# Quantile searches from a sample's bracket, and four moves in the second attention and the expert stage

## The chip, the cores and the metric

The kernel runs on one core of a Trainium2 chip. The core has a matrix engine (TensorE, PE in the profile; its weight loads are the row PEld), a vector engine (VectorE, DVE), an activation engine (ScalarE, ACT), a general engine (GpSimd, POOL) and an engine that only issues DMAs and waits (SyncE, SP). Each runs its own instruction list in order, and they wait for one another by semaphores. The metric is device microseconds of one execution.

## The reference

Two blocks act on 4096 tokens (64 batches of 64) of width 128. Only what the change touches is kept:

```python
x = x + xattn0(layernorm(x), ctx, ctx, mask)      # 16 heads, inner width 64 per head
# quantised feed-forward: both products take an int8-rounded input
amax = max(quantile(abs(h), 0.995), 1e-5)         # one number over ALL of h
q = clip(round(h * 127 / amax), -128, 127) * amax / 127
h1 = q @ ternary(w1).T                            # [4096, 512], then exact gelu
x = x + quantised(gelu(h1)) @ ternary(w2).T       # a second quantile, over 4096 x 512
x = x + xattn1(layernorm(x), ctx, ctx)            # 16 heads of width 8, no mask
# router: the best 2 of 8 experts per token, silu(x w1) * (x w3) @ w2, weighted sum
x = x + experts(x)
```

## The kernel before

Tokens are held as 32 tiles of 128 rows. The stages follow one another: attention 0 in 32 steps; a search for the first quantile (`quantile(0)`, L973 to L1124); the first product in 8 groups of four tiles; a search for the second quantile (`quantile(1)`); the second product in 8 groups; attention 1 in steps t = -3 to 39 (`tiles_deep`, L338), each of which handles several tiles at different depths; and then 40 pairs of expert slots, 28 for the tokens of tiles 0 to 23 and 12 for tiles 24 to 31.

**The search.** While attention 0 and the first product run, DVE keeps the eight largest values of each row piece as candidates (`cand`). `search` (L981) then finds the wanted order statistic bit by bit: each round compares all candidates of a partition with a trial number (L993), PE adds the 128 counts with a matrix of ones (`all_sum`, L1509), and DVE sets or leaves the bit (L996, L998). There are 17 such rounds in the first search (31 bits less the low 14) and 18 in the second (less the low 13); one more count and a "near" step, which sorts out the few candidates that are left (L1006 to L1031), end it. If a test at the end fails, a branch goes through all the data instead (`search_all`, L1033). In the second search PE does the key and value products of attention 1 (`kv1`, L1511) between the rounds, one per round, 16 in all; ACT copies their results out (L697, L698).

**Attention 1.** In each step PE makes the scores of tile t in two rounds of 32-row pieces (L1607; the second waits for the first, as both write the same banks), DVE takes the maximum and subtracts it (L1194, L1197), ACT takes the exponential (L778), PE transposes (L1444), and so on. POOL normalises a tile (L514), adds a bias (L516), builds the masked keys for four heads a piece (`keys1`, L485), and raises a variance to a power (L524). From step 20 on POOL also scatters finished rows to HBM for the experts, one indirect DMA per row half and tile (`scatter_row`, L552), as many per step as `scattered_by` says: one a step from 20, three from 29, four from 32, 48 in all for tiles 0 to 23. The weights of the experts are split into a high part (ACT, L784, at t = 28 and 29) and a low part (POOL, L530, at t = 30 and 31). Routing goes in batches of 8 tiles: DVE picks experts (`choose`, L1248), PE ranks (`rank`, L1590), ACT copies the ranks, DVE turns them into places (`place`, L1276) and, once per phase, into tables of slots (`tables`, L1290).

**Pairs.** SP loads the rows of a pair (L378) after all 48 scatters have landed and the table is ready; PE transposes, multiplies by the expert's weights (L1683 to L1685), ACT applies silu (L803), DVE gates (L1338) and scales the result (L1347), POOL scatters it (`scatter_part`, L563). At most four results may wait for POOL. Batch 3 (tiles 24 to 31) is ranked by PE within pair 0, placed and tabled by DVE in pair 1, and its 16 row scatters stand in POOL's list behind the scatters of pairs 0 to 3, four behind each. After the pairs SP loads the parts, DVE adds them to x, SP stores.

Of the kernel before, what the change touches and what calls it, by code (L numbers as in the profile page):

```python
# [7 lines left out]
P = 128  # L8
# [4 lines left out]
QH = HEADS // 4  # L13
DKV0 = 64
# [12 lines left out]
W = GRP * P  # L27

# [28 lines left out]
TABLE = BITS + 3 * len(LOW_BITS)  # L57


def bit_table():  # L60


    p = np.arange(P)
    cols = [np.full(P, 1 << k) for k in range(BITS - 1, -1, -1)]
    for low in LOW_BITS:
        cols += [np.full(P, (1 << low) - 1), p << (low - 7), p >> (14 - low)]
    return np.stack(cols, 1).astype(np.int32)
# [22 lines left out]
def build(nc, a, out):  # L90
# [26 lines left out]
    with ctx:  # L117
# [34 lines left out]
        hmask = sb("hmask", [P, QH])  # L152
# [4 lines left out]
        tbits = sb("tbits", [P, 4], i32)  # L157
        CANDS = TOK // P * HC * 8
# [49 lines left out]
        km = [cs[:, QH * P * r:QH * P * (r + 1)].rearrange("p (j n) -> p j n", j=QH) for r in range(2)]  # L208
# [114 lines left out]
        def _(sp):  # L323
# [9 lines left out]
            for dst, src in ((w1f, a["w1T"]), (w2f.rearrange("p (c d) -> p c d", c=HC), a["w2T"].rearrange("(c p) d -> p c d", p=P)),  # L333
                             (lng[:, :], a["lng"]), (lnb[:, :], a["lnb"]), (bit_i[:, :], a["bit_i"]), (bit_f[:, :], a["bit_f"])):
                sp.dma_start(dst, src).then_inc(sem("ffn_in"), 16)
# [18 lines left out]
            sp.wait_ge(sem("constants_set"), 3)  # L354
# [3 lines left out]
            sp.dma_start(ctxT[:, :], a["ctxT"]).then_inc(sem("ctx_again"), 16)  # L358
# [6 lines left out]
            sp.dma_start(w2e.rearrange("p (e c d) -> p e c d", e=EXP, c=FC), a["we2"].rearrange("e (c p) d -> p e c d", p=P)).then_inc(sem("we_in"), 16)  # L365
# [46 lines left out]
        def _(pool):  # L412
            nc.gpsimd.memset(mhalf[:, :], -0.5).then_inc(sem("constants_set"), 1)
            nc.gpsimd.memset(ones[:, :], 1.0).then_inc(sem("constants_set"), 1)
            nc.gpsimd.memset(filler[:, :], 1.0).then_inc(sem("constants_set"), 1)
            pool.wait_ge(sem("constants_set"), 1)
# [64 lines left out]
            pool.wait_ge(sem("ffn_in"), 16 * 6)  # L481
            tiles(pool, rows0, TILES + 3)
            def keys1(t, r):

                nc.gpsimd.tensor_tensor(km[r], k_all[:, ds(t * P, P)].unsqueeze(1).to_broadcast([P, QH, P]),  # L485
                                        hmask[:, :].unsqueeze(2).to_broadcast([P, QH, P]), ALU.mult).then_inc(sem("km_ready"), 1)

# [17 lines left out]
            def heads1(t, r):  # L505
# [11 lines left out]
                if has(t) and has(t, 2):  # L517

                    pool.wait_ge(sem("s1_psum"), 4 * t + 4)
                    keys1(t + 2, r)  # L520
# [4 lines left out]
                if TILES - 2 <= t < TILES:  # L525

                    n = t - (TILES - 2)
                    pool.wait_ge(sem("w_high"), n + 1)
                    cols = slice(EXP * FF * n, EXP * FF * (n + 1))
# [35 lines left out]

            for p in range(ALL):
# [7 lines left out]
        def _(act):  # L574
# [31 lines left out]
            def weight_sums():  # L606

                act.wait_ge(sem("ffn_in"), 16 * 6)
# [43 lines left out]
            act.wait_ge(sem("constants_set"), 3)  # L652
# [37 lines left out]

            act.wait_ge(sem("cand1"), GROUPS)
# [46 lines left out]
            def step1(t, r):  # L738
# [40 lines left out]
                if TILES - 4 <= t < TILES - 2:  # L779

                    act.wait_ge(sem("we_in"), 16 * 3)
                    n = t - (TILES - 4)
                    cols = slice(EXP * FF * n, EXP * FF * (n + 1))
# [11 lines left out]

            high(0)
            top_exp(3)
            for p in range(ALL + 1):
# [12 lines left out]
                if p == 0:  # L811
                    copy_ranks(3, 5)
# [3 lines left out]
        def _(dve):  # L816
# [87 lines left out]

            def ternary_weights():

                dve.wait_ge(sem("wabs_total"), 1)
                for n, (wf, wq) in enumerate(((w1f, w1q[:, :]), (w2f, w2q[:, :, :].rearrange("p c d -> p (c d)")))):
# [7 lines left out]
            def step0(t, q):  # L916
# [28 lines left out]
                if has(t, -4) and not (isinstance(t, int) and t == TILES + 2):  # L945
                    largest0(t - 4)
                if waiting:
# [33 lines left out]
            def search(data, rank, turn):  # L981

                n = data.shape[1]
                low = LOW_BITS[turn]
                high = BITS - low
                mask, upper, lower = (bit_i[:, BITS + 3 * turn + k:BITS + 3 * turn + k + 1] for k in range(3))
                link(nc.vector.memset(tb, 0))
                link(nc.vector.memset(step, 0))

                link(nc.vector.tensor_reduce(col[:, 44:45], data.rearrange("p (s n) -> p s n", n=8)[:, :, 7], AX.X, ALU.max))  # L990
                link(nc.vector.tensor_copy(trial, bit_i[:, 0:1]))
                for k in range(high):
                    all_sum(nc.vector.tensor_scalar(scr[:, 0:n], data, trial.bitcast(fp32), None, ALU.is_ge, ALU.add, accum_out=cnt),  # L993
                            lambda: (link(nc.vector.tensor_tensor(tb, tb, step, ALU.bitwise_or)),
                                     link(nc.vector.tensor_tensor(pre, tb, bit_i[:, k + 1:k + 2], ALU.bitwise_or))))
                    link(nc.vector.tensor_scalar(step, total, float(rank), bit_f[:, k:k + 1], ALU.is_ge, ALU.mult))  # L996
                    if k + 1 < high:
                        link(nc.vector.tensor_tensor(trial, pre, step, ALU.bitwise_or))  # L998
                link(nc.vector.tensor_tensor(tb, tb, step, ALU.bitwise_or))
# [767 lines left out]
```

## Time and profile before

| | us |
|---|---|
| runs | 1000.59, 1004.60, 1004.86 |
| median | 1004.6 |
| profiled execution, its own time | 1000.93 |
| its span, first to last instruction | 999.1 |

The profile's page gives the busy share of the span: PE 77%, DVE 68%, ACT 49%, POOL 45%. Its mean granted TensorE clock is 0.861 of full speed. A share over the whole span says little here, as each stage has another limit; the stage is read first, then the wait that ends last in it.

### The profile page before, as it was taken

How to read it: one execution, taken by the hardware profiler on the slowest of the kernel's cores; microseconds unless marked ns; L12 is line 12 of the kernel's file. 1: busy time of each engine (PE TensorE's matmuls, PEld its weight loads, DVE VectorE, ACT ScalarE, POOL GpSimd, SP SyncE). 2: the span in 40 equal slices, each digit the busy share in tenths (PEclk: the TensorE clock that was granted, in tenths of full speed). 3: DMA queues.
4: the chain of work that ended last, by engine and by line, in shares of the span. 5: the costliest groups of instructions: out<-in, count | busy, mean ns of one | idle time of the engine just before them, and what ended most of it. 6: DMA issues, size and time to landing. Idle time of an engine off the chain costs nothing.

```text
span 999.1 us, 19085 instructions
## 1 busy us (share of the span) xinstructions
PE 770.6 (77%) x6067; PEld 574.0 (57%) x6069; DVE 678.7 (68%) x1754; ACT 493.7 (49%) x941; POOL 445.6 (45%) x519
## 2 busy tenths in 40 slices
PE   5699999999999997235673369999996306789992
PEld 5577777777777775212251236766674205678772
DVE  2867777777777777767888677788867414334463
ACT  2465566556655654007730757888856102334440
POOL 0535554555455545100000056555856761775563
PEclk9899999999999999557876559999957557989996
DMA  9622232222322100200002010000000111232274
GB/s 239 151 59 58 58 74 71 57 57 73 69 57 57 31 4 1 85 0 0 1 0 84 1 42 3 1 2 3 15 13 17 44 51 47 76 85 81 68 201 126
DMA packets 77161, 54.00 MB, mean 54 GB/s; under 512 B 10363, under 2 KB 73086, under 8 KB 76704
## 3 DMA queue, kind: packets, MB, share of 16 engines
q1 hardware_dynamic: 72480, 44.53, 17.7%
q0 software_dynamic: 4608, 8.54, 2.6%
q8 instruction: 40, 0.66, 0.3%
q14 instruction: 33, 0.27, 0.1%
HBM read 23.50 MB, written 30.59 MB: 54 GB/s over the span
## 4 chain that ended last, share of the span: by engine, by line
PE 56%; DVE 15%; issue 11%; POOL 7%; ACT 7%; DMA 3%; SPq 1%; DVEq 0%; POOLq 0%; ACTq 0%
PE ps L1457 6%; PE ps L1416 6%; PE ps L1444 5%; PE ps L1402 4%; POOL rows L552 4%; PE ps L1403 3%; PE ps L1404 3%; PE ps L1434 3%; PE ps L1433 3%; PE ps L1435 3%; PE ps L1607 2%; DVE cs L993 2%; PE ps L1707 2%; PE ps L1509 2%; PE ps L1683 1%
## 5 line engine op out<-in xcount | busy, mean ns | idle before, releaser
L563 POOL DMA_INDIRECT parts<-h x80 | 79.8, 997 | 67.0 <-DVE h L1347 49.7
L458 POOL TENSOR_TENSOR sm<-sm,sinv 128x1024 f32<-128x1024 f32 x32 | 60.9, 1904 | 92.1 <-DVE sinv L955 92.1
L903 DVE COPY ctxT<-ps 64x1024 f32<-64x1024 f32 x64 | 78.5, 1227 | 33.5 <-PE ps L1435 32.9
L485 POOL TENSOR_TENSOR cs<-h,hmask 128x512 f32<-128x512 f32 x32 | 33.1, 1036 | 151.8 <-DVE col L1120 145.7
L597 ACT COPY wide<-ps 128x512 f32<-128x512 f32 x128 | 75.1, 587 | 49.1 <-PE ps L1404 44.6
L455 POOL TENSOR_TENSOR sm<-sm,smx 128x1024 f32<-128x1024 f32 x32 | 60.9, 1904 | 79.2 <-DVE smx L935 79.2
L604 ACT COPY ctxT<-ps 64x1024 f32<-64x1024 f32 x64 | 64.4, 1006 | 48.7 <-PE ps L1435 44.7
L1402 PE MATMUL ps<-x_high,split_a 128*128 (+1 forms) x256 | 82.3, 321 | 6.6 <-ACT xnT L591 4.9
L1322 DVE TENSOR_TENSOR cl_ring<-ps,ch_ring 128x256 fp32r<-128x256 f32 x40 | 17.0, 424 | 93.9 <-ACT ch_ring L794 93.9
L1444 PE MATMUL ps<-ident,sm 128*128 128x128 f32 x512 | 74.3, 293 | 4.3 <-POOL sm L458 3.1
L1403 PE MATMUL ps<-x_low,split_a 128*128 (+1 forms) x256 | 73.3, 286 | 0.0
L1404 PE MATMUL ps<-x_high,split_b 128*128 (+1 forms) x256 | 72.9, 285 | 0.0
L552 POOL DMA_INDIRECT rows<-wide,slot x64 | 64.3, 1005 | 18.0 <-issue 17.3
L1457 PE MATMUL ps<-ctxT,pT 128*64 128x128 f32 x1024 | 71.0, 283 | 1.1 <-ACT pT L626 1.1
L1444 PEld LDWEIGHTS ps<-ident,sm 128*128 128x128 f32 x512 | 62.8, 151 | 8.1 <-POOL sm L458 4.1
L803 ACT ACTIVATE sm<-ps 128x512 f32<-128x512 f32 x40 | 23.9, 598 | 80.4 <-PE ps L1685 80.4
L1416 PE MATMUL ps<-wide,xnT 128*64 128x512 f32 x256 | 62.0, 605 | 0.0
L1457 PEld LDWEIGHTS ps<-ctxT,pT 128*64 128x64 f32 x1024 | 56.2, 139 | 10.0 <-ACT pT L626 2.2
L1402 PEld LDWEIGHTS ps<-x_high,split_a 128*128 128x128 f32 x256 | 49.7, 194 | 19.7 <-ACT wide L597 8.2
L1509 PE MATMUL ps<-cnt,ones_r 128*128 128x2 f32 x45 | 15.6, 347 | 55.9 <-DVE cs L993 40.7
L931 DVE TENSOR_TENSOR sm<-ps,absb 128x512 f32<-128x512 f32 x64 | 41.2, 686 | 23.0 <-PE ps L1416 22.9
L1194 DVE TENSOR_REDUCE smx<-ps 128x16 f32<-128x1024 f32 x32 | 39.1, 1222 | 26.0 <-PE ps L1607 26.0
(263 smaller groups left out, 2157.9 us busy)
## 6 DMA issues: line engine op xcount, KB each, us to landing
rows<-filler SPq DMA_DIRECT2D x28, 660.0 KB, 5.6
h<-rows SPq DMA_DIRECT2D x80, 66.0 KB, 1.9
cs<-parts SPq DMA_DIRECT2D x8, 512.0 KB, 4.9
ctxT<-in_ctxT SPq DMA_DIRECT2D x2, 1024.0 KB, 10.0
ctxT<-in_ctxT SPq DMA_DIRECT2D x1, 2048.0 KB, 7.5
ctxT<-in_we SPq DMA_DIRECT2D x2, 1024.0 KB, 6.5
out<-x_sb SPq DMA_DIRECT2D x8, 256.0 KB, 2.7
parts<-h POOLq DMA_INDIRECT x80, 2.3
```

Source lines behind the costliest of these rows:

```text
L455: nc.gpsimd.tensor_tensor(s3, s3, bc(smx, r), ALU.subtract).then_inc(sem("shifted"), 1)
L552: nc.gpsimd.indirect_dma_start(xs[:, :], bass.IndirectOffsetOnAxis(ap=slot[:, k, t:t + 1], axis=0), row[k][:, t, :], None, bounds_check=RO ...
L563: nc.gpsimd.indirect_dma_start(ybuf[:, :], bass.IndirectOffsetOnAxis(ap=xt[:, 2 * x8 + j, D:D + 1].bitcast(i32), axis=0), y[:, 2 * q + j, ...
L597: nc.scalar.copy(u_sb[:, q // 2, h:h + 2, :].rearrange("p h k -> p (h k)"), u_bank(t, k)).then_inc(sem("u_ready"), 1)
L604: nc.scalar.copy(vp[64 * s:64 * s + 64, r, b, :], v_ps[64 * b:64 * b + 64, :]).then_inc(sem("v_act"), 1)
L903: nc.vector.tensor_copy(vp[64 * s:64 * s + 64, r, b, :], v_ps[64 * b:64 * b + 64, :]).then_inc(sem("v_dve"), 1)
L1402: mm(dst, mTh[:, h, :], ctxh[:, cols], start=True, stop=False)
L1403: mm(dst, mTh[:, h, :], ctxl[:, cols], start=False, stop=False)
L1404: ins = mm(dst, mTl[:, h, :], ctxh[:, cols], start=False, stop=True)
L1416: ins = mm(ps[64 * b:64 * b + 64, s, :], xnT[:, 64 * b:64 * b + 64], u_sb[:, q // 2, HALF * s:HALF * s + HALF, k:k + 64], start=True, stop ...
L1444: ins = nc.tensor.transpose(pT_ps[:, P * c:P * c + P], sm[:, r, P * c:P * c + P], ident[:, :])
L1457: ins = mm(o_ps[64 * b:64 * b + 64, 0:D], pT[:, c, 64 * b:64 * b + 64], vp[:, r, b, D * c:D * c + D], start=(c == 0), stop=(c == HALF - 1))
```

## The change

- **Searches.** DVE takes the 15th and 16th largest of 192 candidates of each partition (`sample`), in step 28 of attention 0 and before the last group of the first product. PE averages them over the partitions, for the second search ACT applies gelu to the mean, and `bracket` makes a window of 2^20 units in the last place around it. `search` starts with bit 19: 6 and 7 rounds. Its steps are now sums of floating-point numbers instead of bit operations. Two more tests send a value outside of the window to `search_all`.
- **Key and value products.** Two of the 16 come ahead of the rounds, two behind each of the first two rounds, one behind each other round, and four within the near step.
- **Scores.** Up to step 19 the masked keys are built for eight heads a piece, and PE makes the scores in one round of 64-row pieces.
- **Weight split.** ACT's part is cut in four and stands in steps -3 to 0, POOL's is cut in eight and stands in steps 2 to 9.
- **Row scatters.** Two a step from step 20, three from 28, four from 33.
- **Batch 3** is ranked, copied and placed before pair 0; its table is made in pairs 2 to 4, a third in each; its first eight row scatters stand ahead of pair 0's scatter, the other eight one behind every second pair.

```diff
+SPAN_BITS = 20
+SAMPLE = 192
+STEPS = [SPAN_BITS - low + 4 for low in LOW_BITS]
+KV_AT = (4, 6, 7, 8, 9, 10, 11, 12)
+KV_NEAR = (14, 15, 16, 16)
...
+                first, slots = (0, HALF) if t < NARROW else (HALF, QH)
...
-                if TILES - 2 <= t < TILES:
+                if 2 <= t < 10:
-                    n = t - (TILES - 2)
-                    cols = slice(EXP * FF * n, EXP * FF * (n + 1))
+                    n = t - 2
+                    pool.wait_ge(sem("w_high"), n // 2 + 1)
+                    cols = slice(W * n, W * (n + 1))
...
-                return min(max(0, t - 20) + 2 * max(0, t - 29) + max(0, t - 32), 2 * PHASES[0][1])
+                return sum(min(2 * BATCH, rate * max(0, t - first)) for first, rate in ((20, 2), (28, 3), (33, 4)))
...
+            late_rows(0, 8)
             for p in range(ALL):
                 scatter_part(p)
-                if p < 4:
-                    for n in range(4 * p, 4 * p + 4):
-                        scatter_row(PHASES[1][0] + n // 2, n % 2)
+                if p % 2:
+                    late_rows(8 + p // 2, 9 + p // 2)
...
-                if TILES - 4 <= t < TILES - 2:
-                    act.wait_ge(sem("we_in"), 16 * 3)
+                if t < 1:
+                    act.wait_ge(sem("we_in"), 16 * 2)
+                    n = t + 3
...
+            top_exp(3)
+            copy_ranks(3, 5)
             high(0)
-            top_exp(3)
...
+            def sample(part):
+                n = scr[:, HID:HID + SAMPLE]
+                link(nc.vector.max(col[:, 12:20], part))
+                link(nc.vector.scalar_tensor_tensor(n, part, col[:, 19:20], part, ALU.is_lt, ALU.mult))
+                nc.vector.max(col[:, 22:30], n).then_inc(sem("dve_quantile"), 1)
+            def bracket(turn):
...
+                link(nc.vector.scalar_tensor_tensor(base.bitcast(fp32), ulp, -(2.0 ** (SPAN_BITS - 24)), guess, ALU.mult, ALU.add))
...
-                high = BITS - low
+                high = SPAN_BITS - LOW_BITS[turn]
...
-                    link(nc.vector.tensor_scalar(step, total, float(rank), bit_f[:, k:k + 1], ALU.is_ge, ALU.mult))
+                    link(nc.vector.tensor_scalar(more, total, float(rank), size[k], ALU.is_ge, ALU.mult))
...
             for part in range(3):
                 choose(3, part)
+            place(3)
...
-                if p == 1:
-                    place(3)
-                    tables(1)
+                if 2 <= p < 5:
+                    tables(1, p - 2)
...
-                for k in range(BITS - LOW_BITS[turn] + 1):
+                for k in range(SPAN_BITS - LOW_BITS[turn] + 1):
                     all_sum()
-                    if turn == 1 and k < KV:
-                        kv1(k)
+                    if turn == 1:
+                        products_until(KV_AT[k])
...
+            products_until(2)
             quantile(1)
...
-                    for v in range(2):
+                    rounds, slots = (1, HALF) if t < NARROW else (2, QH)
+                    for v in range(rounds):
...
-            pe.wait_ge(sem("w_split"), 2)
+            rank(3, 5)
+            pe.wait_ge(sem("w_split"), 8)
+            pe.wait_ge(sem("late_in"), 16 * 2)
```

## Rows read from the trace of the kernel before

**Rows 1.** Windows view: stretch, length, busy PE PEld DVE ACT POOL, PEclk, DMA share, GB/s.
```profile
456.20:491.20 35.00, 21.39 (x94) 7.49 (x96) 29.93 (x144) 33.23 (x58) 0.00 (x0) 0.92 0.00 1
491.20:555.20 64.00, 34.05 (x126) 22.22 (x126) 50.90 (x158) 13.13 (x34) 0.00 (x0) 0.70 0.10 33
588.60:690.60 102.00, 94.80 (x1225) 66.78 (x1225) 79.31 (x189) 78.17 (x204) 59.90 (x82) 0.92 0.05 12
690.60:737.50 46.90, 43.67 (x518) 33.26 (x516) 39.22 (x103) 33.10 (x91) 32.52 (x42) 0.83 0.04 12
737.50:784.60 47.10, 28.78 (x346) 22.29 (x345) 34.99 (x99) 25.42 (x65) 29.74 (x25) 0.72 0.07 21
784.60:819.40 34.80, 5.66 (x19) 4.01 (x19) 6.87 (x30) 2.88 (x12) 27.18 (x29) 0.50 0.15 51
```
**Rows 2.** Source view of L996, once a round: first search, then second.
```profile
L996 DVE TENSOR_SCALAR tbits<-ps,bit_f x17: 217/218/220, 412.4 to 435.9; 128x1 int32<-128x1 f32 x17
...
L996 DVE TENSOR_SCALAR tbits<-ps,bit_f x18: 217/219/220, 495.1 to 532.7; 128x1 int32<-128x1 f32 x18
```
**Rows 3.** Chain of waits in the second search: start, us, what.
```profile
494.94 1.06 PE ps L1520 x4
496.00 0.85 PE ps L1522 x2
...
539.31 3.79 PE ps L1533 x4
```
**Rows 4.** Windows view in the second search, columns as in rows 1.
```profile
498.00:502.00 4.00, 4.00 (x14) 2.59 (x13) 3.31 (x11) 1.30 (x4) 0.00 (x0) 0.50 0.00 2
504.00:508.00 4.00, 2.17 (x14) 1.37 (x13) 3.61 (x11) 1.62 (x5) 0.00 (x0) 1.00 0.00 0
```
**Rows 5.** Chain of waits in attention 1, two steps that follow each other.
```profile
653.21 1.11 PE ps L1444 x8
...
658.05 1.11 PE ps L1444 x8
```
**Rows 6.** Three steps (windows), POOL's keys (source), a 128x1024 operation of POOL (page).
```profile
651.30:665.85 14.55, 14.06 (x199) 10.15 (x195) 11.66 (x27) 12.29 (x34) 8.42 (x13) 1.00 0.01 2
...
L485 POOL TENSOR_TENSOR cs<-h,hmask x32: 1029/1036/1048, 555.3 to 747.0; 128x512 f32<-128x512 f32 x32
...
L458 POOL TENSOR_TENSOR sm<-sm,sinv 128x1024 f32<-128x1024 f32 x32 | 60.9, 1904 | 92.1 <-DVE sinv L955 92.1
```
**Rows 7.** Timeline of attention 1: maxima of two steps; weight split and DVE beside it.
```profile
731.75 1.22 DVE L1194 TENSOR_REDUCE smx<-ps 128x16 f32<-128x1024 f32 x1 [2.07 <-PE ps L1607]
739.90 1.22 DVE L1194 TENSOR_REDUCE smx<-ps 128x16 f32<-128x1024 f32 x1 [1.18 <-PE ps L1607]
...
748.09 1.88 ACT L784 CAST split_cd<-ctxT 128x2048 fp32r<-128x2048 f32 x1
...
756.90 4.50 POOL L530 TENSOR_TENSOR w_low<-ctxT,split_cd 128x2048 fp32r<-128x2048 f32 x1
...
758.69 2.79 DVE L1255 TENSOR_TENSOR absb<-absb 128x64 f32<-128x64 f32 x1
761.52 0.22 DVE L1256 TENSOR_TENSOR absb<-absb,rconst 128x64 f32<-128x64 f32 x1
```
**Rows 8.** Timeline of POOL at the end of attention 1: a power, scatters.
```profile
784.61 0.60 POOL L524 TENSOR_TENSOR absb<-absb,mhalf 128x1 f32<-128x1 f32 x1 [0.47 <-DVE absb L1216]
...
818.45 0.97 POOL L552 DMA_INDIRECT rows<-wide,slot  x1 [0.31 <-issue]
```
**Rows 9.** Silu of all pairs and of 24 undisturbed ones (source); batch 3 on DVE (timeline).
```profile
L803 ACT ACTIVATE sm<-ps x40: 597/597/605, 829.5 to 975.6; 128x512 f32<-128x512 f32 x40
...
L803 ACT ACTIVATE sm<-ps x24: 597/597/605, 890.1 to 964.6; 128x512 f32<-128x512 f32 x24
...
835.54 0.22 DVE L1279 TENSOR_TENSOR absb<-absb,rconst 128x64 f32<-128x64 f32 x1
...
841.70 0.17 DVE L1311 TENSOR_SCALAR tab_row<-absb 1x24 int32<-1x24 f32 x1
```

More of the change, by code:

```diff
@@ L157, in build @@
         tbits = sb("tbits", [P, 4], i32)
+        step_c = sb("step_c", [P, sum(STEPS)])
+        steps_f = sb("steps_f", [P, max(STEPS)])
+        mean_w = sb("mean_w", [P, P])
         CANDS = TOK // P * HC * 8
@@ L946, in step0 @@
                     largest0(t - 4)
+                if isinstance(t, int) and t == TILES - 4:
+                    dve.wait_ge(sem("cand0"), SAMPLE // 8)
+                    sample(cand[:, 0:SAMPLE])
                 if waiting:
@@ L983, in search @@
                 n = data.shape[1]
-                low = LOW_BITS[turn]
-                high = BITS - low
-                mask, upper, lower = (bit_i[:, BITS + 3 * turn + k:BITS + 3 * turn + k + 1] for k in range(3))
-                link(nc.vector.memset(tb, 0))
-                link(nc.vector.memset(step, 0))
+                high = SPAN_BITS - LOW_BITS[turn]
+                size = [steps_f[:, k:k + 1] for k in range(STEPS[turn])]
+                base, probe, more, ahead = (v.bitcast(fp32) for v in (tb, trial, step, pre))
@@ L997, in search @@
                     if k + 1 < high:
-                        link(nc.vector.tensor_tensor(trial, pre, step, ALU.bitwise_or))
-                link(nc.vector.tensor_tensor(tb, tb, step, ALU.bitwise_or))
-                link(nc.vector.tensor_tensor(trial, tb, mask, ALU.bitwise_or))
-                most = trial.bitcast(fp32)
-                all_sum(nc.vector.tensor_scalar(scr[:, 0:n], data, most, None, ALU.is_gt, ALU.add, accum_out=cnt))
+                        link(nc.vector.tensor_tensor(probe, ahead, more, ALU.add))
@@ L1004, in search @@
+                link(nc.vector.tensor_tensor(base, base, more, ALU.add))
+                link(nc.vector.tensor_tensor(probe, base, size[high - 1], ALU.add))
+                all_sum(nc.vector.tensor_scalar(scr[:, 0:n], data, probe, None, ALU.is_ge, ALU.add, accum_out=cnt))
                 link(nc.vector.tensor_scalar(col[:, 47:48], total, -1.0, float(rank), ALU.mult, ALU.add))
-                link(nc.vector.scalar_tensor_tensor(scr[:, 0:n], data, most, data, ALU.is_le, ALU.mult))
+                link(nc.vector.scalar_tensor_tensor(scr[:, 0:n], data, probe, data, ALU.is_lt, ALU.mult))
@@ L1134, in first_product @@
                     nc.vector.tensor_scalar(q16[:, n, :], q16[:, n, :], QMAX, QMIN, ALU.min, ALU.max).then_inc(sem("q0_ready"), 1)
+                if isinstance(g, int) and g == GROUPS - 1:
+                    dve.wait_ge(sem("cand1"), g)
+                    sample(cand[:, 0:4 * SAMPLE].rearrange("p (k n) -> p k n", n=4 * HC * 8)[:, :, 3 * HC * 8:])
                 if has_group(g):
@@ L1149, in _ @@
             dve.wait_ge(sem("cand1_gelu"), 1)
+            bracket(1)
+            dve.wait_ge(sem("cand1_gelu"), 2)
             quantile(cand[:, :], wide[:, :], TOK * HID, GELU_LEAST, 1)
@@ L1231, in step1 @@
                     place(2)
-                    tables(0)
+                    for part in range(3):
+                        tables(0, part)
             dve.wait_ge(sem("w1_in"), 16 * 11)
@@ L1569, in _ @@
             groups_deep(pe, first_product)
+            pe.wait_ge(sem("dve_quantile"), 3)
+            pe.wait_ge(sem("hid_ready"), GROUPS * HC)
+            for k in range(2):
+                ins = mm(ps[:, 0, 0:1], mean_w[:, :], col[:, 28 + k:29 + k], start=(k == 0), stop=(k == 1))
+            ins.then_inc(sem("wabs_total"), 1)
+            products_until(2)
             quantile(1)
```

150 lines of the change are left out of this document (94 added, 56 removed).

## The prediction, made before the changed kernel ran

> **What bounds the kernel now.** The windows are read first, one for each stage [rows 1], then in each the wait that ends last. In the first product DVE has no slack (29.93 of 35.0 us busy, the rest the group hand-over). In a search nobody is full: DVE, PE and DVE again take turns, so the stage lasts rounds times stride [rows 2]. In the second search the chain of waits [rows 3] puts the key and value products on that path too: a round's sum cannot start before the product ahead of it in PE's list is through. Attention 1 up to step 19 has PE at 94.80 of 102.0 us; its loop is seen in the chain, where the transposes of two successive steps stand 4.84 us apart [rows 5], with ACT at 12.29 and POOL at 8.42 us in three steps [rows 6]. From step 20 POOL comes near: 32.52 of 46.9 us. At the end POOL alone holds the stage: 27.18 of 34.8 us, while PE has 5.66 and the granted clock is 0.50 [rows 1]. The pairs have an undisturbed stride and stalls on top of it [rows 9].
>
> **Part 1, the first search.** L996 runs 17 times from 412.4 to 435.9 us [rows 2]: 16 strides of 1.469. From 17 rounds to 6 is 11 fewer: −16.2. Added ahead of the ternary weights, where DVE is on the path, are the copy of the mean and five chained one-column operations, each at most 0.22 as L996 is [rows 2]: +1.2. Two tests more, less the set-up that is dropped: +0.4. The sample itself (three short operations, about 1.1 us on DVE) stands in step 28 of attention 0; I take it as hidden there, else +1.1. Sum −14.6 (−15.5 to −13).
>
> **Part 2, the second search.** 18 rounds from 495.1 to 532.7 [rows 2] are 17 strides of 2.212; 11 fewer are −24.3. The stride is longer than in the first search as each round also carries a product. The sample adds 1.2 on DVE where DVE is the bound [rows 1]. The bracket costs nothing: it runs while ACT applies gelu to the candidates; without that cover it is +1.1. The 16 products are still there. One lasts 1.06 + 0.85 = 1.91 us in the chain [rows 3]; that is at the half clock, as PE is granted 0.50 at 498 to 502 with 4.00 of 4.00 busy, and 1.00 at 504 to 508 with the same 14 products in 2.17 [rows 4]. At full clock one is thus about 1.0. Rounds 0 and 1 now carry two each and the near step four, all on the path, less what DVE's own work beside them covers. Eight of those at 1.0 are 8.0, of which I let DVE's own work cover four fifths (it is busy 3.61 of 4.00 at 504 to 508 [rows 4]): +1.5. All at half clock are 15.3; with half of it covered, +8. Below nothing: the near matmuls took 3.79 at half clock [rows 3]; PE kept busier could run them at full clock, a gain of up to 1.9, so −0.7 net. I keep +1.5, as the clock was 1.00 in the later rounds. With the test +0.2: −21.4 (−23.6 to −14.5).
>
> **Part 3, attention 1.** *Scores.* One round in place of two saves PE its wait between them, about 0.4 us a step. PE's scores are not in the loop of 4.84 us [rows 5], which goes from ACT's exponential over the transposes; so nothing, but for the first step, −0.5. POOL pays: its keys go from 128x512 at 1.04 us to 128x1024, for which the nearest row is 1.90 [rows 6]: +0.87. *Low parts.* POOL's subtract over 2048 columns takes 4.50 [rows 7], a quarter of it 1.13. A step of POOL is 8.42/3 = 2.81 [rows 6]; in steps 2 to 9 it becomes 2.81 + 0.87 + 1.13 = 4.81, against a stride of 4.85. That is hidden only if nothing else slips, so +1.5 (0 to +4). *High parts.* ACT's casts, 1.88 per 2048 columns [rows 7], come in steps −3 to 0, where the pipeline fills: 0 (to +0.5). *Scatters.* 26 of them stand between 784.6 and 818.5 us with three powers of 0.60 [rows 8]: (34.8 − 1.8)/26 = 1.27 each. The new plan issues one more a step in steps 20 to 27: POOL 32.52/8 = 4.07 [rows 1] becomes 5.34 of a stride of 5.86: hidden, +2.5 for slips (0 to +8). By POOL's last powers it then has 17 left instead of 26: 9 x 1.28 = −11.5. *The end.* ACT's two casts leave steps 28 and 29, where strides were long: −2.0. L1255, which took 2.79 us and ended with POOL's subtract, where its neighbour L1256 took 0.22 [rows 7], gets that back: −2.6. SP has one small load more, in a queue with slack: 0. Sum −0.5 + 1.5 + 2.5 − 11.5 − 2.0 − 2.6 = −12.6 (−18 to 0).
>
> That L1255 ends as POOL's subtract ends is what the Trainium skill says of the two engines ("GPSIMD Engine Reference", § 8. Key points): POOL shares its SBUF interfaces with VectorE, and they collide when a VectorE instruction is in a 2-port mode or has two SBUF inputs. The trace agrees (2.79 against 0.22), and the rule speaks against the change: eight pieces of a subtract now run beside DVE's full steps, and if each held DVE for its whole 1.13 us, steps 2 to 9 would lose 9 us, an estimate, instead of the 1.5 above.
>
> **Part 4, the pairs.** The silu runs 40 times from 829.5 to 975.6 us, 146.1; in 24 undisturbed pairs the stride is (964.6 − 890.1)/23 = 3.24 [rows 9], and 39 such strides are 126.4. The other 19.7 us are stalls: batch 3's place and table hold DVE for 6.3 us in pair 1 (835.5 to 841.9 [rows 9]), and 16 row scatters at 1.27, 20.3 us, stand in POOL's list behind pairs 0 to 3, where only four results may wait. After: 126.4, plus 0.7 at the start, 1.3 at the end and 1.0 for the table's thirds: 129.4, or −16.7 (−18 to −6). What hides the moved work: place(3) needs some 10 us of short operations, while POOL issues its last 17 scatters (21.6 us) of phase 0, which pair 0 waits for. The first eight late rows (10.2 us) run while pair 0's rows are loaded and multiplied. The other eight stand one behind every second pair, 0.64 a pair; a pair's own two scatters at 1.27 are 2.55: POOL has 3.19 of 3.24. New waits: PE's ranking of batch 3 is ahead of pair 0, with `w_split`, the loads and the first turned rows queued behind it; all of these are later than the ranking, unless DVE's choice of batch 3 is late.
>
> **The sum.** −14.6 − 21.4 − 12.6 − 16.7 = −65.3. The profiled execution took 1000.93 us, so 935.6. That one is 3.7 under the median of 1004.6 and near the fastest run; taking about half of the distance, I predict **937**.
>
> **Rivals.** *(a) The clock falls.* If POOL, at 4.81 of 4.85 and 5.34 of 5.86, becomes the bound of steps 2 to 9 and 20 to 27, PE waits in each step, and its clock may go to the lower level. Two maxima of DVE stand 8.15 us apart, 731.75 and 739.90 [rows 7], in the stretch with PE 28.78 of 47.10 busy and the clock at 0.72 [rows 1]. Against: PE was 94.80 of 102.0 us busy with the clock at 0.92, and a slip of 0.1 a step leaves it so. Price: half of the 16 steps at 8.15 instead of 4.85 or 5.86, a mean of +2.8 each: +22, so 959. Chance 0.12. On this the Trainium skill ("TensorE: Matmul & The Clock Gate", § What's actually happening) says that TensorE's clock goes by how active the engine has been; the trace agrees, 0.50 where PE had 5.66 of 34.8 us [rows 1].
>
> *(b) The products of the second search run at half clock.* With fewer rounds PE has less time to come up to the full clock, which it had only after 502 us before [rows 4]. Eight doubled products at 0.9 more, 7.2, less the 1.5 taken: +5.7, so 943. Chance 0.13.
>
> *(c) Slower than before: the window misses.* If the quantile is not in the bracket, the test at the end sends DVE and PE through all the data. At least 32 rounds over 4 pieces of 128x1024 or more, three operations each at 1.22 [rows 7]: 468 us for the first search, four times that, 1874, for the second; so some 1400 us, or 2800. It decides from the point where the sample's mean is off by more than half the window. Against: from the reference's own inputs the mean of the 15th and 16th largest is 7.02 and the quantile 6.98, with 0.25 to either side; for the second, 2.66 and 2.69 with 0.125. Chance 0.03.
>
> *(d) The pairs don't get free.* The late rows are moved, not removed, and POOL at 3.19 of 3.24 may stay late through pair 15 so that DVE waits for the ring as before: half of the 20.3 us come back: 947. Chance 0.08.
>
> **How the numbers follow.** The forecast itself has 0.64, with 0.02 in it for several mishaps that cancel the gain. The ends of the parts, taken together, give 1000.9 − 75 = 926 and 1000.9 − 33.5 = 967; that all lie at one end is unlikely. Below, the fastest run is 4 under the median, and the parts may each be somewhat better: 918. Above, (b), (d) and most of the slips of part 3 are to be held, and half of (a): 958. Range **918 to 958**. About 0.5% (5 us) is what a measurement of this kernel can tell from no change. Every case but (c) and those mishaps is faster by far more. Faster 0.95, same 0.02, slower 0.03.
>
> **What would show it.** Part 1: seven counts of a search in place of 18, at a stride of 1.47. Part 2: eight at about 2.2 to 3.2, with PE's clock above 0.5 in them, or (b). Part 3: a stride of 4.85 to 5.05 in steps 2 to 9 and of 5.9 to 6.2 in steps 20 to 27, or, with POOL at nine tenths and the clock low, (a); some 22 us from POOL's last power to its last scatter of phase 0. Part 4: 39 strides of silu in about 129 us with no step of DVE over 2 us between pairs, or, with waits of DVE for POOL's scatters in pairs 1 to 15, (d). The branch into all the data shows by itself (c). The forecast fails most likely where POOL is filled to the brim, in parts 3 and 4.

## The result, and the profile after

The changed kernel takes 938.6 us in the median of four runs (928.84 to 940.19), the kernel before 1004.7 (1000.59 to 1020.07). The ratio of the fast runs is 0.9329, 95% interval 0.9258 to 0.9401; it leaves out the 1020.07 us of the kernel before, 1.9% over that kernel's fastest run. The forecast was 937, within 918 to 958. The profiled execution took 928.84 us (span 926.5) and is the fastest of the four, so its rows are read beside those of a second profile of the same kernel (span 930.9, own time 933.6, in a set with a median of 932.55).

Some windows of the first profile, from the first product on (length, then busy PE, PEld, DVE, ACT and POOL, then the granted clock, DMA share, GB/s):

```profile
443.00:478.00 35.00, 23.68 (x96) 7.59 (x96) 29.89 (x142) 33.14 (x57) 0.00 (x0) 0.88 0.00 0
478.00:514.90 36.90, 26.20 (x116) 18.26 (x116) 30.27 (x91) 13.44 (x35) 0.00 (x0) 0.79 0.04 11
568.00:602.20 34.20, 31.06 (x398) 21.72 (x398) 29.95 (x60) 28.95 (x74) 34.20 (x37) 1.00 0.01 2
653.80:719.40 65.60, 57.76 (x718) 43.46 (x718) 56.12 (x146) 46.23 (x124) 51.83 (x62) 0.86 0.09 28
719.40:751.90 32.50, 15.13 (x118) 13.04 (x118) 16.12 (x60) 9.48 (x30) 17.20 (x20) 0.55 0.09 30
751.90:773.50 21.60, 6.20 (x19) 4.62 (x19) 6.77 (x29) 2.85 (x9) 15.69 (x17) 0.50 0.26 70
773.50:903.20 129.70, 124.51 (x762) 100.98 (x761) 68.68 (x180) 56.42 (x116) 79.94 (x81) 0.98 0.39 104
```

The second row is the second search: 64.0 us in [rows 1], 36.9 here. The third lies in steps 2 to 9 of attention 1, with POOL busy for all of 34.20 us and the clock at 1.00. The row of 129.70 us is the time from the first silu to the last, 146.1 in [rows 9].

To set measured against forecast, both traces are cut at four events; the forecast's terms are sorted into the same stretches (a sample's 1.2 us falls into the first one, the start of attention 1 with its 0.5 into the second):

| stretch, ending at | before | forecast | first profile | second profile |
|---|---|---|---|---|
| first count of the second search | 493.2 | −13.4 | 481.2: −12.0 | 480.0: −13.2 |
| first maximum of attention 1 | 101.0 | −23.1 | 75.3: −25.7 | 76.8: −24.2 |
| last scatter of phase 0 issued | 224.2 | −12.1 | 205.2: −19.0 | 210.5: −13.7 |
| end | 180.7 | −16.7 | 164.8: −15.9 | 163.6: −17.1 |
| sum | 999.1 | −65.3 | −72.6 | −68.2 |

Everywhere the second profile is within 1.6 us of the forecast. The first one gains 5.3 us more than the second in the third stretch, and that is where executions of the same kernel differ (below). The rounds' source view (counts and shapes, min/median/max in ns, first and last start) and that of silu:

```profile
L1050 DVE TENSOR_SCALAR tbits<-ps,steps_f x13: 217/219/220, 414.6 to 495.9; 128x1 f32<-128x1 f32 x13
...
L836 ACT ACTIVATE sm<-ps x40: 597/598/605, 773.5 to 903.2; 128x512 f32<-128x512 f32 x40
```

L1050 stands where L996 stood [rows 2]: 13 times, 6 and 7, instead of 17 and 18.

### The profile page after: what moved, and what is told of

Its sections match the earlier page's. It is cut to its first block, busy times and chain, and to the rows that moved or that the text cites. A ratio compares the mean times of both kernels' runs of the same rounds, so it can differ in the third digit from the quotient of the medians.

```text
span 926.5 us, 18616 instructions
## 1 busy us (share of the span) xinstructions
PE 752.5 (81%) x5895; PEld 559.4 (60%) x5895; DVE 654.5 (71%) x1637; ACT 495.3 (53%) x944; POOL 463.0 (50%) x526
## 4 chain that ended last, share of the span: by engine, by line
PE 59%; DVE 10%; issue 10%; POOL 9%; ACT 8%; DMA 2%; SPq 0%; DVEq 0%; POOLq 0%; ACTq 0%
PE ps L1523 6%; PE ps L1482 6%; PE ps L1510 5%; PE ps L1468 5%; POOL rows L577 4%; PE ps L1796 4%; PE ps L1469 3%; PE ps L1470 3%; PE ps L1499 3%; PE ps L1500 3%; PE ps L1501 3%; PE ps L1772 2%; PE ps L1773 2%; PE ps L1774 2%; PE ps L1785 2%
## 5 line engine op out<-in xcount | busy, mean ns | idle before, releaser
L588 POOL DMA_INDIRECT parts<-h x80 | 80.1, 1001 | 49.5 <-DVE h L1414 29.2
L510 POOL TENSOR_TENSOR cs<-h,hmask 128x1024 f32<-128x1024 f32 (+1 forms) x32 | 50.4, 1577 | 107.2 <-DVE col L1176 106.4
L627 ACT COPY wide<-ps 128x512 f32<-128x512 f32 x128 | 75.3, 588 | 49.7 <-PE ps L1470 45.3
L1510 PEld LDWEIGHTS ps<-ident,sm 128*128 128x128 f32 x512 | 62.3, 150 | 8.4 <-ACT sm L810 4.9
L1389 DVE TENSOR_TENSOR cl_ring<-ps,ch_ring 128x256 fp32r<-128x256 f32 x40 | 17.0, 425 | 69.7 <-ACT ch_ring L826 69.6
L1499 PE MATMUL ps<-split_cd,ch_ring 128*128 128x512 f32 x128 | 51.9, 405 | 0.8 <-ACT wide L627 0.8
L1500 PE MATMUL ps<-split_cd,ch_ring 128*128 128x512 f32 x128 | 51.3, 401 | 0.0
```

What stands on the lines that cost most here:

```text
L588: nc.gpsimd.indirect_dma_start(ybuf[:, :], bass.IndirectOffsetOnAxis(ap=xt[:, 2 * x8 + j, D:D + 1].bitcast(i32), axis=0), y[:, 2 * q + j, ...
L627: nc.scalar.copy(u_sb[:, q // 2, h:h + 2, :].rearrange("p h k -> p (h k)"), u_bank(t, k)).then_inc(sem("u_ready"), 1)
L1499: mm(dst, ch_ring[:, r, :], wc[:, heads], start=True, stop=False)
L1500: mm(dst, ch_ring[:, r, :], wd[:, heads], start=False, stop=False)
L1510: ins = nc.tensor.transpose(pT_ps[:, P * c:P * c + P], sm[:, r, P * c:P * c + P], ident[:, :])
```

## The experiments

All edits are made to the changed kernel, and all times are medians of four or five runs. They are compared with the 932.55 us of the first experiment, and by the traces where medians are too coarse.

**1. The same kernel again**, with no edit.

> The changed kernel once more, nothing edited. Its profiled execution took 928.8 us, its median 938.6, at a mean clock of 0.882 against 0.874: the other executions lose some 10 us somewhere that the first trace cannot show. Theory 1 (rival a of the prediction): the loss lies in attention 1, where POOL fills steps 2 to 9 (34.20 of 34.20 us); strides of 6 to 8 us with the clock at 0.50 appear in steps 2 to 27, about 10 us in all. Theory 2: it lies elsewhere (a search, the products, attention 0), and the strides of steps 2 to 27 repeat within 1 us.

Measured: 932.55 us (930.89 to 933.64), ratio 0.9271 (0.9241 to 0.9300). In this profile steps 1 to 19 repeat the first one within 1 us (the maxima 0 to 20 take 97.5 us against 97.3). Steps 20 to 31 do not: 70.7 us instead of 65.6. With the same 718 matmuls the window reads:

```profile
654.30:725.00 70.70, 61.79 (x718) 46.83 (x718) 57.94 (x145) 46.28 (x124) 51.68 (x62) 0.79 0.08 26
```

So neither theory holds as it was put. The clock costs some 5 us, as theory 1 has it, but not where POOL is full: steps 2 to 9 have strides of 3.8 to 5.0 us in both and a clock of 1.00. The dips, strides of mostly 6 to 8 us with a mean clock of 0.50 to 0.75, lie from step 20 on. Six profiles show how far they reach in that stretch, each with 718 matmuls (scatters_back and before have fewer scatters in it, split_back and before have the weight split in it; the others are alike there):

| profile | length, us | PE busy | clock |
|---|---|---|---|
| scatters_back | 64.6 | 58.33 | 0.84 |
| changed, first | 65.6 | 57.76 | 0.86 |
| changed, second | 70.7 | 61.79 | 0.79 |
| before | 72.0 | 61.88 | 0.79 |
| span23_ulp | 78.6 | 71.85 | 0.67 |
| split_back | 82.1 | 72.17 | 0.67 |

Dips are not bound to that stretch: the kernel before has a stride of 6.45 us at a clock of 0.74 in step 8.

**2. Scores in two rounds again.**

```diff
-NARROW = 20
+NARROW = 0
```

> Scores in two rounds of 32-row pieces again in every step, keys for four heads a piece: POOL gets 0.87 us a step back up to step 19, PE takes some 0.4 us more a step. Theory 1: neither is in the loop of 4.85 us a step, so the time is that of the changed kernel within 2 us. Theory 2: PE's wait between the rounds is in the loop, 20 steps x 0.4 = +8 us. Theory 3: POOL at the brim in steps 2 to 9 is what lets the clock fall, so relieving it gives 5 to 10 us back (-5 to -10).

Measured: 932.63 us (ratio 0.9281, 0.9230 to 0.9333): theory 1. The scores' share of the change moves nothing in the median, and in the profile the strides from step 8 to 17 agree with those of the changed kernel's first profile within 0.02 us: PE's second round is not in the loop, which the prediction put over ACT's exponential and the transposes [rows 5]. Nor does POOL's relief in steps 2 to 9 give anything back. The profile itself takes 101.6 us from the maximum of step 0 to that of step 20, against 97.3 and 97.5, as one dip falls ahead of step 20 (step 18: 7.28 us at a clock of 0.51, instead of 4.25 and 3.94 at 1.00); one execution does not show whether the second round brought it.

**3. The other way: scores in one round to the end.**

```diff
-NARROW = 20
+NARROW = 32
```

> Scores in one round, and keys for eight heads a piece, in all 32 steps and not only up to step 19. Theory 1: what makes strides of 7 to 8 us at half clock appear in steps 20 to 31 (5 to 8 of them in a profiled execution) is PE's double round with its wait; with one round they go, 5 to 10 us less. Theory 2: they come from the stalls for DVE's and ACT's routing work, and POOL, which has 37 of 46 us in steps 20 to 27 and gets 0.87 a step more, is at the brim with its two scatters: 0 to +5.

Measured: 932.66 us (931.56 to 933.47): theory 2. In its profile steps 20 to 31 take 69.6 us with POOL busy for 58.96 of them, and most of POOL's powers in steps 20 to 27 are 6.2 us apart: what PE saves, POOL's larger keys take, and with them DVE, busy for 63.5 us instead of 56.1 and 57.9 in the two profiles of the changed kernel.

**4. The weight split back at the end.**

```diff
-                if 2 <= t < 10:
-                    n = t - 2
-                    pool.wait_ge(sem("w_high"), n // 2 + 1)
-                    cols = slice(W * n, W * (n + 1))
+                if TILES - 2 <= t < TILES:
+                    n = t - (TILES - 2)
+                    pool.wait_ge(sem("w_high"), n + 1)
+                    cols = slice(EXP * FF * n, EXP * FF * (n + 1))
...
-                if t < 1:
+                if TILES - 4 <= t < TILES - 2:
...
```

> The weight split back at steps 28 to 31 (two casts of ACT, two subtracts of POOL of 4.5 us), all else as changed. Theory 1: +4.6 us at the end (2.0 for the casts, 2.6 for the stalled DVE block), less what steps 2 to 9 slip with it now (0 to 1.5): +3 to +5. Theory 2: the 9 us of POOL's subtracts push its scatters too, since POOL is the bound of the end: +9 or more. Theory 3: the pieces in steps 2 to 9 cost as much there as they save: 0 or below.

Measured: 939.1 us (932.84 to 944.81; ratio 0.9321, 0.9264 to 0.9377), 6.6 over the first experiment, but the intervals overlap. The granted clocks of the four runs, 0.861 and 0.870 in the two longer ones against 0.876 and 0.879, say that part of this is the dips of steps 20 to 31 (82.1 us in its profile). Theory 3 has nothing for it. The medians do not decide between 1 and 2, but the traces do, as experiment 10, which changes only the searches, fell into the same dips: its strides of steps 20 to 29 agree with those here within 0.02 us, and only that of step 30 differs, 12.88 us here and 9.49 there. From the maximum of step 20 to POOL's last power it is 115.0 us here and 111.2 there: the late split costs 3.8 us, theory 1. In step 30 DVE's block starts 0.8 us later, with a cast of ACT ahead of it, and is then held for 2.8 us. The stall of DVE beside POOL's subtract is back (timelines of DVE and of POOL: start, us, engine, line, operation; waits in brackets):

```profile
727.73 4.51 POOL L555 TENSOR_TENSOR w_low<-ctxT,split_cd 128x2048 fp32r<-128x2048 f32 x1
```

```profile
729.26 3.06 DVE L1317 TENSOR_TENSOR absb<-absb 128x64 f32<-128x64 f32 x1
732.36 0.23 DVE L1318 TENSOR_TENSOR absb<-absb,rconst 128x64 f32<-128x64 f32 x1
```

L1317 ends at 732.32, within 0.1 us of POOL's 732.24, as L1255 did in [rows 7].

**5. The row scatters' schedule back.**

```diff
-                return sum(min(2 * BATCH, rate * max(0, t - first)) for first, rate in ((20, 2), (28, 3), (33, 4)))
+                return min(max(0, t - 20) + 2 * max(0, t - 29) + max(0, t - 32), 2 * PHASES[0][1])
```

> Only the schedule of the 48 row scatters goes back (one a step from 20, three from 29, four from 32). Theory 1 (part 3 of the prediction): 9 more scatters stand behind POOL's last power, +11.5 us from that power to the last scatter of phase 0 (9.8 in the changed kernel, so about 21), and the time is +10 to +12, less 0 to 2.5 that steps 20 to 27 get back. Theory 2: POOL's idle time of 5.1 and 7.5 us in steps 31 to 33 takes some of them in: +5 or less.

Measured: 940.6 us (935.6 to 948.33; ratio 0.9359, 0.9295 to 0.9423), 8.0 over the first experiment. In the traces the time from POOL's last power to the last scatter of phase 0 is 22.6 us instead of 9.8: +12.8, where 11.5 were forecast. But the powers themselves come 2.3 us sooner (30.2 us from the last maximum instead of 32.5), because fewer scatters stand between them. Behind the last maximum the schedule is thus worth 10.5 us. Part of it is paid back earlier: steps 22 to 24, all at a clock of 1.00, take 15.85 us here and in the kernel before, 17.53 in the second profile of the changed kernel. In the latter, DVE's L1281 takes 1.74 and 1.75 us in steps 22 and 23 instead of 0.34, and ends within 0.1 us of the end of POOL's keys (L510). That is theory 1, which let steps 20 to 27 get 0 to 2.5 us back.

**6 and 7. Batch 3: only its late rows back, and all of it back.**

```diff
-            late_rows(0, 8)
             for p in range(ALL):
                 scatter_part(p)
-                if p % 2:
-                    late_rows(8 + p // 2, 9 + p // 2)
+                if p < 4:
+                    late_rows(4 * p, 4 * p + 4)
```

(Experiment 7 has this and puts `rank(3, 5)` and `copy_ranks(3, 5)` back into pair 0, `place(3)` and all three parts of `tables(1)` into pair 1.)

> Only the 16 row scatters of batch 3 go back behind the scatters of pairs 0 to 3, four each; batch 3 is still placed ahead of pair 0 and its table is made in pairs 2 to 4. Theory 1: of the 16.3 us that the pairs gained, POOL's lateness is the larger part, since 20.3 us of scatters meet a ring of four results: the 39 strides of silu take 129.7 + 10 to 13. Theory 2 (a variant of rival d): without the place in pair 1 the lag has enough slack to die out: +3 or less.

> Batch 3 entirely back: ranked within pair 0, placed and tabled in pair 1, 16 row scatters behind pairs 0 to 3. Theory 1: the 39 strides of silu take 146 us as before (+16), and the time from the last scatter of phase 0 to the first silu stays at 11.8, as the place was hidden there: total +16. Theory 2: the place before pair 0 had cost something ahead of the pairs, so that the undoing gives part back: +12 or less.

Measured: 946.1 us (ratio 0.9389, 0.9336 to 0.9443) with only the rows back, 947.9 us (0.9441, 0.9376 to 0.9506) with all of it. The 39 strides of silu take 142.6 and 146.4 us against 129.3 (first experiment); from the last scatter of phase 0 to the first silu it is 11.2 us in both and 11.6 there. So the place is hidden ahead of pair 0, and theory 1 holds in both. The two stalls do not add up: the rows alone cost 13.3, the place and table on top of them 3.8 more, though they hold DVE for 6.3 us [rows 9]. They make POOL's list start only 3.4 us later: its first scatter of a result comes 14.4 us after the first silu instead of 11.0, and from there on POOL works off the same backlog.

The delay is not where I had looked for it. With only the rows back, pairs 1 to 9 run at 3.2 to 4.5 us and pairs 10 and 12 take 9.8 and 10.0. The chain of waits there (start, us, what):

```profile
803.51 0.97 POOL rows L577
...
804.79 0.97 POOL parts L588
...
806.06 2.23 DMA parts<-h
808.31 0.28 SPq L400
...
810.15 3.23 DMA h<-rows
...
813.42 0.69 PE ps L1755 x2
```

POOL's late rows hold up the scatter of a pair's result (L588); only when that has landed may SP load the rows of the pair eight further on (L401), and PE waits for those. The chain goes by the ring of eight loaded rows. The ring of four results closes too, but for less: DVE's result (L1413) waits 0.42 us for the landing at 808.29 and 2.07 us for the one at 823.62.

**8. Three products a round, none ahead.**

```diff
-KV_AT = (4, 6, 7, 8, 9, 10, 11, 12)
+KV_AT = (3, 6, 9, 12, 12, 12, 12, 12)
...
-            products_until(2)
             quantile(1)
```

> Key and value products of the second search: none ahead of the rounds, three behind each of the first four rounds, the rest as in the change. The changed kernel's strides there are 2.17 us, as long as DVE's own loop; two products take 4 x 0.98/2 = 1.96 at full clock. Theory 1: three take 2.9 + 0.27 for the sum, 1.0 more than the loop, four times: +4 us at full clock, and the first ones, at half clock, 5.9: up to +9. Theory 2 (rival b): the two products ahead cost as much as they save, the clock is at 1.00 in any case: 0 to +2.

Measured: 936.0 us (932.89 to 938.96; ratio 0.9306, 0.9258 to 0.9354), and in the trace 18.0 us from the first count of the second search to the last, against 13.0 and 14.0 in the two profiles of the changed kernel. Its strides are 4.53, 3.09, 2.97 and 2.98, then 2.17: theory 1, the first at half clock, the rest at full. As the edit also takes away the two products ahead, the run does not price the lead by itself. How two a round cost nothing is seen in the chain of waits of the changed kernel (first profile); one product is L1592 with L1594:

```profile
482.53 0.27 PE ps L1579
482.80 0.55 PE ps L1592 x4
483.35 0.43 PE ps L1594 x2
483.79 0.45 PE ps L1592 x4
484.23 0.43 PE ps L1594 x2
...
484.70 0.27 PE ps L1579
```

From one sum (L1579) to the next it is 2.17 us, and 2.17 us is DVE's own loop in the rounds that carry one product. Here the products take 0.98 and 0.88 us, against 1.91 in [rows 3]; the clock is 0.99 from 482 to 486 us and 1.00 from there to 494. In the second profile it is 0.54 from 482 to 484 us, and one round takes 3.00 us; six of the twelve profiles with this arrangement have such a stride, of 2.6 to 3.3 us. In experiment 8 the first one still runs at half clock:

```profile
481.32 0.37 PE ps L1579
481.70 1.06 PE ps L1592 x4
482.76 0.85 PE ps L1594 x2
483.61 0.85 PE ps L1592 x4
```

**9. A window eight times as wide.**

```diff
-SPAN_BITS = 20
+SPAN_BITS = 23
-KV_AT = (4, 6, 7, 8, 9, 10, 11, 12)
+KV_AT = (4, 6, 7, 8, 9, 10, 11, 12, 12, 12, 12)
```

> The window of both searches is eight times as wide (2^23 units instead of 2^20), so each search has three rounds more, 9 and 10 in place of 6 and 7; the products stand where they stood. Theory 1: a round costs its stride, 3 x 1.47 = +4.4 in the first search and 3 x 2.17 = +6.5 in the second, +10.9 in all, and what lies behind each search only moves. Theory 2: part of it is hidden (loads that a search waits for anyway) or given back by the clock: +7 or less.

Measured: 2711 us (ratio 2.697, 2.683 to 2.711), foreseen by neither theory. The rounds cost what theory 1 says (11.9 us instead of 7.4 in the first search, 20.4 instead of 13.0 to 14.0 in the second), and then the second search went through all the data; the costliest groups (line, engine, operation, names, shapes, count; busy us, mean ns; idle before) are those of `search_all`:

```profile
L1111 DVE TENSOR_SCALAR_CACHE_REDUCE absb<-absb,tbits 128x1024 f32<-128x1024 f32 x512 | 655.0, 1279 | 18.1
L1109 DVE SCALAR_TENSOR_TENSOR absb<-wide 128x1024 f32 x512 | 627.4, 1225 | 215.6 <-DVE col L1113 205.9 <-DVE col L1106 9.7
```

512 pieces are 32 rounds over 16 pieces. From the last count to the first maximum of attention 1 it is 1824.5 us instead of 62.9: one miss of the second search costs 1762 us.

**10. The wide window, scaled by the unit of the guess.** A wider window that misses is a contradiction, unless it does not lie around the guess. `bracket` takes its steps' unit from the window's lower end. With 2^23 units that end is 2.660 − 1.0 = 1.660, below a power of two, where the unit is half as large; the steps up from it reach 2.660 and not 3.660, and the quantile of 2.687 is outside. To the kernel of experiment 9:

```diff
-                link(nc.vector.tensor_tensor(ulp.bitcast(i32), base, exponent, ALU.bitwise_and))
```

> The wide window of span23 again, but the steps are scaled by the unit of the guess and no longer by that of the window's lower end. In span23 the second guess is about 2.660, the lower end 1.660; below 2 the unit is half as large, so the 2^23 steps reach only 1.0 up, to 2.660, under the quantile of 2.687, and the branch through all the data was taken. Theory 1: that is the whole cause: no branch now, and six rounds more cost 3 x 1.47 + 3 x 2.17 = +10.9 over the changed kernel, 941 to 950. Theory 2: the search missed for another reason (the window itself, or the products' rounds), and the time stays near 2711.

Measured: 938.7 us (937.32 to 951.07), no branch: theory 1. The two searches' rounds take 11.8 and 19.8 us in the trace, 4.4 and 5.8 over the second profile of the changed kernel, so 10.2 in all. The medians differ by 6.1 and the ratios to the kernel before, 0.932 and 0.927, by some 5 us; with a few us of clock either way in steps 20 to 31, that is as near as they can tell.

**11 and 12. The table of phase 0 later, and four scatters a step from step 28.** The scatters' end has a gap. In the first profile POOL stands idle ahead of a power (POOL's timeline, the idle time and its releaser in brackets):

```profile
730.82 0.98 POOL L577 DMA_INDIRECT rows<-wide,slot  x1 [0.30 <-issue]
739.31 0.59 POOL L549 TENSOR_TENSOR absb<-absb,mhalf 128x1 f32<-128x1 f32 x1 [7.52 <-DVE absb L1277]
```

DVE reaches L1277, which the power waits for, only at 739.07, as it makes the table of phase 0 ahead of it (first and last row of 18, DVE's timeline), which nobody needs before the last scatter has landed at 764.0:

```profile
732.48 0.16 DVE L1358 TENSOR_SCALAR absb<-absb 1x8 f32<-1x8 f32 x1
...
737.62 0.18 DVE L1377 TENSOR_SCALAR tab_row<-absb 1x56 int32<-1x56 f32 x1
...
739.07 0.15 DVE L1277 TENSOR_SCALAR absb<-absb 128x1 f32<-128x1 f32 x1
```

```diff
                 if t == 32:
                     place(2)
+                if t == 34:
                     for part in range(3):
                         tables(0, part)
```

> One edit against the changed kernel: the table of phase 0 (5.3 us of short DVE operations, 732.5 to 737.8 us in the trace) moves from step 32 to step 34. Theory 1: it holds up the next power of POOL, which stands idle for 7.5 us (731.8 to 739.3) ahead of scatters that end the stage; moving it gives 4 to 6 us: -5. Theory 2: the end of the stage is set by DVE's choice and ranking of batch 3 behind it, or POOL's scatters have slack: 0 within 1.5.

Measured: 930.4 us (925.5 to 934.61; ratio 0.9264, 0.9211 to 0.9317). Its profile has the same steps 20 to 31 as the second one of the changed kernel (70.7 us in both), and from there to POOL's last power it takes 27.6 us instead of 32.5: −4.9, theory 1 in the trace. The median alone (−2.2) does not tell it from nothing. Twelve also fills POOL's idle time in step 31 (only the rates are shown):

```diff
-((20, 2), (28, 3), (33, 4))
+((20, 2), (28, 4), (33, 4))
```

> The table of phase 0 in step 34, and four in place of three row scatters a step from step 28, so that batch 1 is through by step 31. Theory 1: the table's move brought the last power of POOL 4.9 us forward in the trace (32.5 to 27.6 us from the last maximum); with fewer scatters between the powers the last scatter comes another 2 us earlier: 6 to 8 us under the changed kernel's 930 to 939, so about 925 to 930 with the clock as it falls. Theory 2: the steps 28 to 31, where POOL then has a fourth scatter, slip by as much as is saved: the time of table_later, 926 to 934.

Measured: 923.1 us (919.79 to 925.92; ratio 0.9204, 0.9154 to 0.9254). All four runs are under all eight of the changed kernel's (928.84 to 940.19), so this version beats both kernels; from the last maximum to the last power it is 26.4 us. What is left of POOL's waits there:

```profile
721.88 0.60 POOL L549 TENSOR_TENSOR absb<-absb,mhalf 128x1 f32<-128x1 f32 x1 [1.33 <-DVE absb L1277]
...
732.61 0.58 POOL L549 TENSOR_TENSOR absb<-absb,mhalf 128x1 f32<-128x1 f32 x1 [4.49 <-DVE absb L1277]
```

## Why the prediction was right, and where it was not

**Part 1 held.** The first search's rounds take 7.4 us instead of 23.6: −16.2, as reckoned. Its first count comes 2.2 and 1.1 us later in the two profiles, where 1.2 was put for the bracket, and from its last count to the first of the second search it is 2.0 and 1.9 us longer, where 1.6 was put for the tests and the second search's sample.

**Part 2 was mis-sized by its products.** I put +1.5 for "Rounds 0 and 1 now carry two each and the near step four". In the first profile they cost nothing (strides of 2.17 throughout), in the second one 0.8 (one stride of 3.00, at half clock). The step that failed is the share that I left uncovered: two products and the sum take exactly DVE's loop. Rival (b), +5.7, did not come; experiment 8 shows that it takes three a round, and no lead, to reach a size like it. The four products in the near step cost nothing either: from the last round's count to the first maximum of attention 1 it is 62.3 and 62.9 us, against 63.3 before. The near matmuls did not gain: 3.66 and 3.78 instead of 3.79 us, still at half clock.

**Part 3 was right in sum, by terms that partly made up for each other.** Steps 2 to 9 did not slip (+1.5 forecast), though POOL was busy for all of the 34.20 us: the maxima of steps 0 and 20 are 97.30 us apart in the first profile, and 97.28 in experiment 4, which has no subtract there. The scatters behind the last power fell by 12.8 (11.5 forecast), as 8 stand there instead of 18:

```profile
751.89 0.58 POOL L549 TENSOR_TENSOR absb<-absb,mhalf 128x1 f32<-128x1 f32 x1
...
761.67 0.97 POOL L577 DMA_INDIRECT rows<-wide,slot  x1 [0.30 <-issue]
```

But the powers came 2.1 us later than before, which I had overlooked: a scatter put ahead of a power delays that power. The +2.5 for slips in steps 20 to 27 is borne out by 1.7 us in steps 22 to 24 (experiment 5); the rest can't be told from the dips. The −4.6 for the casts and the DVE block is 3.8 by experiment 4, with the cast worth 0.8 where 2.0 was put and the held operation 2.8 where 2.6 was. That the third stretch of the table still came out 1.6 us beyond the forecast in the second profile is luck, as much as the dip in step 8 of the kernel before (6.45 us instead of 4.85), which has no counterpart there.

The estimate by the Trainium skill ("GPSIMD Engine Reference", § 8. Key points), 9 us lost in steps 2 to 9, was not borne out, and the operands say why in part: the same rule names VectorE instructions in a 2-port mode or with two SBUF inputs. L1255 of the kernel before [rows 7] and L1317 above read both operands from SBUF and were held for 2.79 and 3.06 us. DVE's long operations in the steps read from PSUM; L1258 (`sm<-ps,smx`) took 1.22 to 1.23 us in all 32 steps, eight of them beside the moved pieces. I had applied the rule without looking at the operands. One operation of DVE was held all the same, L1281, which reads one tensor from SBUF and writes to SBUF; whether a 2-port mode is behind it, no row shows. In steps 5 to 10 it took 0.73 to 1.24 us instead of 0.34, and each time it ended within 0.1 us of the end of POOL's wider keys, not of the subtract:

```profile
591.05 1.24 DVE L1281 TENSOR_SCALAR wide<-x_sb,absb 128x128 f32<-128x128 f32 x1
```

```profile
590.29 1.92 POOL L510 TENSOR_TENSOR cs<-h,hmask 128x1024 f32<-128x1024 f32 x1
```

In experiments 2 and 4, with the narrow keys or without the subtract, L1281 takes 0.34 us in these steps, so the two met only where POOL had both. It cost no time here: DVE was busy for 29.95 of 34.20 us, and the strides are those of experiment 4 within 0.2 us.

**Part 4 was right in size and wrong in one mechanism.** 39 strides in 129.7 us, as reckoned (129.4). But "where only four results may wait" is not what the chain goes by: experiment 6 shows the eight loaded rows, at pairs 10 to 12. Nor were the two stalls two prices of 6.3 and some 13: undone one after the other they cost 13.3 and 3.8.

**The rivals.** (a) is half true: the clock does cost steps of 7 to 8 us, in steps 20 to 31, before the change as after it, but not in steps 2 to 9, and no run here ties it to POOL's load. Where the stretch is alike it ranges over 13 us (65.6 to 78.6) with 718 matmuls each. That the clock goes by PE's activity, as the Trainium skill has it ("TensorE: Matmul & The Clock Gate", § What's actually happening), agrees with the stretch ahead of the pairs, where it is 0.50 with PE busy for 6.20 of 21.60 us. But experiment 1 has dips in steps where the first profile, of the same program, has none. What starts one stays open; it was not tried. (c) did not come, but it was priced: 1762 us for the second search against 1874 forecast. Its condition was incomplete: not only a guess that is off by more than half the window misses, but also a guess less than half the window above a power of two, when the quantile is above that guess. For the window of 2^20 units around 2.660 that would be a guess under 2.125, which these inputs are far from. (d) did not come.

**The medians.** The sum was made on the profiled execution and half of its 3.7 us under the median was added. Two sets of the changed kernel have medians of 938.6 and 932.55; the forecast of 937 lies between, and nothing finer than some 5 us can be read from one set.

## What to carry to other kernels

Count a change by stage and by what ends last in it: the stretches of the shorter searches and of the pairs gave three quarters and four fifths of the gain in the two profiles, as stride times count, while the wider scores, cut from an engine that was not in the loop, gave nothing whether undone or extended. When work of an in-order queue is spread out, look at what then stands behind it in the same queue, and at every ring that it feeds: here the ring behind the nearest one closed for longer than the nearest. A guess with a fallback is only as safe as its window on both sides; test it where the number format changes its unit.

## What was not expected of the hardware

POOL ran without a gap for 34.20 us at a stride of 4.83 us per step, with 1.27 to 1.30 us for each 128x512 subtract, where a quarter of the 4.50 us piece would be 1.13; neither DVE's operations with a PSUM operand nor PE's clock (1.00) suffered. DVE's L1281, from SBUF to SBUF, was held beside POOL: for up to 1.75 us instead of 0.34, in step 23 of the second profile over the ends of two operations of POOL (673.07 and 673.48 us) to that of a third (674.47). And one program, run again on unchanged data, had its granted clock in the same 718 matmuls at 0.86 in one execution and 0.79 in another, 5.1 us apart.
